# Cross-attention: VectorE's program without a loop, and the next batch's input statistics at the end of the batch in front

## What was changed

VectorE's hardware loop over passes 0 to 14 is written out as 15 passes of straight code; the other engines keep their loops. The statistics of the inputs move from the front of step 0 to the end of step 7 of the pass in front, behind that step's copies; those that pass 0 needs are taken ahead of the first scores. The order of everything else on VectorE stays. The two conditions on `b` are rewritten because `b` is now always a number.

```diff
@@ def input_normalised(b)
-                    if not isinstance(b, int):
+                    if b >= 0:
                         dve.wait_ge(keys_split.sem, keys_split.at(b - 1, n + 1))
@@ def take_part(b, n)
-                if not (isinstance(b, int) and n < WHOLES):
+                if not (b < 0 and n < WHOLES):
                     dve.wait_ge(low_ready.sem, low_ready.at(b, n + 1 - WHOLES))
...
-            steps = {0: [input_stats, v_part(V1, 1, 1), input_normalised], 1: [v_part(V1, 3, 1), residual_sum, x2_of],
+            def next_input_stats(b):
+                input_stats(b + 1)
+
+            steps = {0: [v_part(V1, 1, 1), input_normalised], 1: [v_part(V1, 3, 1), residual_sum, x2_of],
                      2: [part(0), part(1), part(2)], 3: [best_two, part(3), part(4)], 4: [list_places, part(5), part(6)],
-                     5: [part(7), part(8)], 6: [part(9), v_part(V0, 1, 0), part(10), spread_mask], 7: [part(11), v_part(V0, 3, 0)]}
+                     5: [part(7), part(8)], 6: [part(9), v_part(V0, 1, 0), part(10), spread_mask], 7: [part(11), v_part(V0, 3, 0), next_input_stats]}
...
             dve.wait_ge(weights_split, N_WEIGHTS + 1)
+            input_stats(0)
             probabilities_of(0, 0)
-            with dve.Fori(0, B - 1) as b:
+            for b in range(B - 1):
                 one_pass(b, steps, True)
             one_pass(B - 1, last, False)
```

## What the kernel has to compute

```python
heads, dim_head = (16, 64)
xn = layer_norm(x, g1, b1)                  # x: the context, 256 rows of 256
ln_lat = layer_norm(latents, g2, b2)        # latents: output of self-attention, 256 rows
q = ln_lat @ Wq
kv = jnp.concatenate([xn, ln_lat], axis=1) @ Wkv
k, v = jnp.split(kv, 2, axis=-1)
...
weight = jnp.einsum('bhld,bhnd->bhln', q * scale, k * scale)
weight = jnp.where(full_mask[:, None, None, :], weight, neg)
weight = jax.nn.softmax(weight.astype(jnp.float32), axis=-1).astype(q.dtype)
out = jnp.einsum('bhln,bhnd->bhld', weight, v)
return out.transpose(0, 2, 1, 3).reshape(b, l, heads * dim_head) @ Wout
```

## The kernel as it stood

| what | value |
|---|---|
| time, median of 3 runs | 2531.53 us (2530.78 to 2532.49) |
| profiled execution | 2529.97 us, span 2528.2 us |
| whole span: TensorE, VectorE, ScalarE, GpSimd busy | 91%, 74%, 68%, 42% |
| one pass, 708.00 to 790.50 us (82.50 us): TensorE, VectorE, ScalarE, GpSimd busy | 80.67, 58.39, 56.80, 33.26 us |
| granted TensorE clock in that pass | 1.00 |
| VectorE in that pass: start of the inputs' statistics, start of the V copy behind them | 726.12 us, 728.30 us |

### Its profile

How to read it: one execution, slowest core, us unless ns; L and a number is a source line. 1 busy time by engine, 2 the same in 40 slices (tenths; PEclk the granted TensorE clock), 3 DMA queues, 4 the chain that set the end, 5 groups by cost and what they waited for, 6 DMA issues and landing times. The chain is left out here.

```text
span 2528.2 us, 62593 instructions
## 1 busy us (share of the span) xinstructions
PE 2289.9 (91%) x18072; PEld 1962.0 (78%) x18072; DVE 1860.8 (74%) x5340; ACT 1712.1 (68%) x4375; POOL 1063.2 (42%) x1098
## 2 busy tenths in 40 slices
PE   6899999995999999999999999999996399999990
PEld 5787787774777877788778877887785399999990
DVE  6888888884776677667766776667764387878866
ACT  5788888883766676667666766676664376766752
POOL 4454555536333443344344434343332234444424
PEclk9999999997999999999999999999998699999995
DMA  7565555551000000000000000000000477777766
GB/s 200 136 137 132 128 132 133 130 125 39 18 18 9 9 17 18 17 2 17 18 18 1 17 17 18 9 9 17 18 9 5 150 236 232 235 243 226 240 207 208
DMA packets 161045, 224.40 MB, mean 89 GB/s; under 512 B 33920, under 2 KB 127744, under 8 KB 160640
## 3 DMA queue, kind: packets, MB, share of 16 engines
q1 hardware_dynamic: 151008, 202.42, 28.8%
q0 software_dynamic: 9664, 20.53, 2.4%
q10 hardware_dynamic: 224, 0.00, 0.0%
HBM read 140.15 MB, written 24.01 MB: 65 GB/s over the span
## 5 line engine op out<-in xcount | busy, mean ns | idle before, releaser
L1350 POOL TENSOR_TENSOR x_ox_lo<-x_ox,x_ox_hi 128x256 fp32r<-128x256 f32 x129 | 127.3, 987 | 518.4 <-ACT x_ox_hi L1461 518.4
L1453 ACT COPY x_pt<-x_work 128x512 f32<-128x512 f32 x512 | 263.0, 603 | 93.8 <-PE x_work L1925 93.7
L501 ACT ACTIVATE prob<-prob,low 128x128 f32<-128x128 f32 (+1 forms) x512 | 229.2, 451 | 55.5 <-DVE low L728 55.4
L1941 PE MATMUL x_av<-x_pt,x_vx 128*64 128x256 f32 x2064 | 252.8, 387 | 1.9 <-ACT x_pt L1453 1.9
L1447 ACT ACTIVATE wox<-wox,x_low 128x512 f32<-128x512 f32 x256 | 182.2, 713 | 72.1 <-DVE x_low L1651 72.1
L1343 POOL TENSOR_TENSOR x_k_lo<-x_whole,x_k_hi 128x512 fp32r<-128x512 f32 x128 | 164.3, 1284 | 140.7 <-ACT x_k_hi L1494 135.0
L1631 DVE COPY x_whole<-x_proj 128x512 f32<-128x512 f32 x192 | 132.5, 690 | 119.2 <-PE x_proj L1840 118.0
L1941 PEld LDWEIGHTS x_av<-x_pt,x_vx 128*64 128x64 f32 x2064 | 138.2, 137 | 104.0 <-issue 49.3
L2310 ACT ACTIVATE h_t<-h_bank,b_s 128x256 f32<-128x256 f32 x312 | 131.0, 471 | 105.7 <-PE h_bank L2502 96.7
L2502 PE MATMUL h_bank<-xg_hi,w_hi 128*128 128x256 f32 x624 | 177.8, 285 | 23.7 <-DVE xg_lo L2375 22.3
L2261 POOL DMA_INDIRECT expert_rows<-y_s,tokens x78 | 99.0, 1269 | 233.5 <-DVE y_s L2410 215.5
(11 more groups left out here) (310 smaller groups left out, 8151.4 us busy)
## 6 DMA issues: line engine op xcount, KB each, us to landing
w_s<-w SPq DMA_DIRECT2D x156, 512.0 KB, 4.8
k_parts<-k_hi SPq DMA_DIRECT2D x128, 128.0 KB, 2.4
q_parts<-q_hi SPq DMA_DIRECT2D x128, 128.0 KB, 2.4
k_parts<-pos_parts SPq DMA_DIRECT2D x128, 64.0 KB, 2.4
k_parts<-k_lo SPq DMA_DIRECT2D x64, 128.0 KB, 2.4
q_parts<-q_lo SPq DMA_DIRECT2D x64, 128.0 KB, 2.4
w_s<-expert_rows SPq DMA_DIRECT2D x16, 512.0 KB, 4.9
b_s<-b SPq DMA_DIRECT2D x39, 128.0 KB, 2.9
```

Source lines behind the costliest of these rows:

```text
L501: ins = nc.scalar.activation(s, s, ACT.Exp, bias=low[:, u, c:c + 1], scale=-1.0, accum_out=den[:, u, c:c + 1])
L1350: pool.tensor_tensor(ox_lo[:, m % 2, :], ox[:, m % 2, :], ox_hi[:, m % 2, :].bitcast(F32), ALU.subtract).then_inc(ox_ready.sem, 1)
L1453: nc.scalar.copy(pt[:, PT_AT + u % QUAD, :], work[u % QUAD][:, :]).then_inc(pt_taken.sem, 1)
L1941: ins = matmul(av[DH_X * o:DH_X * (o + 1), 0:S], vx[:, n, DH_X * h:DH_X * (h + 1)], pt[:, u:u + 3:2, n * P:(n + 1) * P], start=(n == 0), s ...
```

## Timing with the edit

New time over old: 0.9874, so faster.

The kernel took 2499.43 us (median of 4 runs, 2497.49 to 2501.75) against 2531.16 us for the kernel before in the same session: a ratio of 0.9874, with a 95% interval of 0.9857 to 0.9891. That is 31.7 us, or 1.3%, faster. The forecast was 2507 us with a range from 2502 to 2520, so the direction was right and the gain larger than the range allowed.

What follows compares the result with a forecast made beforehand. TensorE was taken to bound the stage, busy 80.67 of 82.50 us a pass. Its three waits, 10.3 + 9.5 + 5.1 = 24.9 us, would go, a little staying or returning: 2507 us, range 2502 to 2520.

Steps and rivals of the forecast that it cites:

- the three waits: TensorE in steps 0 to 2, waiting for x2, its transposed copy and the masked scores: all go, 10.3 + 9.5 + 5.1 = 24.9 us.
- the moved statistics: VectorE, step 0: 2.18 us of input statistics leave, so normalisation, next scores and residual sum start some 1.5 us earlier.
- A misread row: VectorE where the program leaves the loop: the same instruction starts 0.36 us after its release by TensorE.
- The other side: VectorE's straight code fetched late, two stops a pass without slack, 15 x 2 x 1.4 us against 25: 2549 us; slower 0.05.

## Afterwards

### Why the prediction was right about the direction and wrong about the size

**The main cause: VectorE's loop boundary.** At each turn of its loop, the jump from the end of the body back to its start, VectorE stood still for 2.76 and 0.79 us, and that lateness made TensorE, which bounds the stage, wait three times in the first steps of the pass: for the masked scores, for the normalised rows x2, and for their transposed copy. With the loop written out and nothing else changed the kernel took 2494.8 us instead of 2531.0, and a pass 79.99 us instead of 82.47, the same pass as after the whole change. With 3.3 us of plain VectorE work put where the stop had been, a pass took 82.02 us again. The prediction named the stop and the three waits, and said that all three would go; that was right. After the change TensorE's matmul rows show no wait in fourteen passes.

**The step that failed: the size of the three waits.** The sum took the idle time ahead of TensorE's matmul rows, 24.9 us in fourteen passes. The passes lost 34.5 us. The same three waits stand in the rows of TensorE's weight loads (PEld) with 34.0 us (kernel before, the stretch of 708 to 1862 us):

```profile
PEld x_proj L1840 <- ACT x_x_t L1465: 12.9, 14, 0.9
PEld x_proj L1824 <- issue: 12.8, 14, 0.9
PEld x_work L1925 <- issue: 8.3, 14, 0.9
```

One of these waits in both views, matmuls first:

```profile
740.50 0.28 PE L1877 MATMUL x_out_sum<-x_wox_lo,x_ox_hi 128*128 128x256 f32 x1
740.62 0.28 PE L1877 MATMUL x_out_sum<-x_wox_hi,x_ox_lo 128*128 128x256 f32 x1
741.65 0.63 PE L1824 MATMUL x_proj<-ident,x_x 128*128 128x128 f32 x4 [0.75 <-DVE x_x L1593]
```

```profile
740.51 0.19 PEld L1877 LDWEIGHTS x_out_sum<-x_wox_hi,x_ox_lo 128*128 128x128 f32 x1
741.62 0.42 PEld L1824 LDWEIGHTS x_proj<-ident,x_x 128*128 128x128 f32 x4 [0.92 <-issue]
```

Matmuls start 0.12 us apart, but each row lasts 0.28 us. While they follow each other the rows overlap and the surplus doesn't show; ahead of a wait, the last row runs on for 0.16 us into time that is lost. So each wait looks shorter than it is, and the lost part counts as busy: for the same work (8642 and 8640 matmuls) TensorE's busy time was 1129.60 us before and 1120.01 after. The weight loads have other gaps too, 100.3 us before and 100.4 after in the same stretch, which stood there with and without the three waits and are no loss. By the weight loads' rows the forecast would have been 2531.5 - 34.0 = 2497.5 us, or 2500.5 with the 3.0 us by which the start was longer (below); 2499.4 was measured. The Trainium skill, "Perfetto Trace Analysis", section "Summary: the profiler window per engine type", says that the end of a TensorE row is an estimate, and its opening warns against matmul busy time because matmuls are pipelined; the 9.6 us of busy time that went while only two of 8642 matmul rows did bear this out.

**A step with the wrong owner: the moved statistics.** The prediction put the earlier normalisation and the earlier x2 down to the 2.2 us of statistics that leave step 0. The times came about as it said (x2 started 1.8 us earlier against the V copy ahead of the turn, 1.5 were forecast; its two instructions took 1.77 us, not 2.57), but without the loop they come about with the statistics in place too: x2 then starts at the same 19.82 us behind that V copy (21.65 before). Ahead of the next V copy VectorE waits 0.98 us for TensorE where the statistics stand in front of it, and 1.24 us where they have left, so they sit in time that it has to spare. With the loop kept and only the statistics moved, the kernel took 2574.9 us, 44 us more than before, since the stop behind them was 5.18 us. The move is no part of the gain.

**What it left out: the start.** The statistics for pass 0 now stand ahead of the first scores, where TensorE has nothing else to do. The longest weight-load wait for these scores grew from 1.4 to 3.3 us (VectorE after the change):

```profile
636.86 0.74 DVE L1585 BATCH_NORM_STATS2 x_stat<-x_x_raw 128x6 f32<-128x256 f32 x2
...
638.79 0.25 DVE L1589 BATCH_NORM_AGGREGATE x_mv<-x_stat 128x2 f32<-128x6 f32 x2 [0.15 <-DVE x_stat L1585]
639.24 0.69 DVE L1651 CUSTOM_DVE_ANT_0 wox<-x_work,x_mask_add 128x512 f32<-128x512 f32 x1 [0.19 <-issue]
```

In this execution the granted clock was 0.72 in the 6 us behind it as well (640 to 646 us), worth an estimated 6 x 0.28 = 1.7 us, and the stretch from the first mask to the second took 117.0 us instead of 114.0; with the loop alone written out it took 113.3. With the loop kept and only the statistics moved, the wait grew to 3.3 us as well, but the clock behind it stayed at 1.00 (639 to 645 us) and the stretch took 114.35 us. So the longer wait alone costs some 0.4 to 1.1 us, and most of the 3.0 came with the clock, which fell behind this wait in one execution and not in the other. The medians with and without the moved statistics (2499.4 and 2494.8) differ by 4.6 us, in two sessions in which the kernel before took 2531.2 and 2531.0; how much of it is the start is not shown.

**A misread row.** The prediction says that outside the loop the first scores start 0.36 us after their release by TensorE. The 0.36 us are the time that VectorE had been idle, ended by that release. The sum doesn't use them.

**The other side didn't come.** The prediction feared that straight code, fifteen times as long, might be fetched late. VectorE's waits in the fourteen passes after the change show no idle time without a releaser.

### What to carry to other kernels

Size a wait of TensorE by the weight loads' rows, less the gaps that these show where nothing is waited for, or by the distance between starts ahead of it and elsewhere, and not by the idle time of the matmul rows, which here hid 9.6 of 34.5 us. A hardware loop's turn on an engine with slack on average can still cost time on the engine that bounds, if the first instructions behind the turn feed it: look for the "issue" gap behind the last instruction of the body. Where the loop must stay, put work without waits last in its body, and anything that waits for its own engine's results further ahead: 3.3 us of such work were free here, and 2.2 us of work with waits cost 3.2 us a pass, TensorE's lower clock behind the longer wait included. The rule rests on these two kernels.

### What the runs showed of the hardware

The turn of VectorE's loop is not a fixed stop. Behind a copy that had itself waited 3.44 us for TensorE it was 2.76 us and then 0.79; behind ten statistics without a wait it was none and then 0.29; behind statistics with waits among them it was 5.18 us. The queue that fetches instructions moved less when the loop was gone, though the program was longer (packets, MB, share of the DMA engines; the kernel before, then the kernel after):

```profile
q14 instruction: 121, 0.99, 0.1%
```

```profile
q14 instruction: 79, 0.65, 0.1%
```

The difference of 42 packets is 3 for each of the 14 turns; the two other kernels that kept the loop moved 121 as well, and the two others without it 79 and 80. The Trainium skill, "Runtime: NRT & Kernel Launch", section "Instruction fetch mechanics", says that a taken branch to code outside the small window that an engine holds has to fetch it by DMA before going on, while straight code is fetched ahead; the packet counts agree, and so do the packets' own times in the traces. At each turn three packets of 8192 bytes come some 2.4 us apart (us; the last column is what started behind a stop):

| kernel | last instruction that waited | packets | start behind the stop |
|---|---|---|---|
| before | V copy, 717.28 | 718.47, 720.88, 723.28 | 720.73 (first scores), 722.83 (third) |
| ten plain statistics ahead of the turn | V copy, 800.89 | 802.01, 804.40, 806.77 | 806.35 (third scores) |
| statistics with waits ahead of the turn | last statistics, 808.19 | 809.32, 811.72, 814.11 | 813.62 (first scores) |

Over all turns of these three traces the first packet comes 1.0 to 1.4 us behind the start of the last instruction that waited, whether or not plain work follows it; so plain work hides the fetch, and waits put it off. The instructions behind the stops start 2.2 to 2.3 us behind the first packet or 1.9 to 2.1 us behind the second. The kernels without the loop show no such group in the passes, but single packets some 39 us apart, and no stop. By these times the stop is the fetch. Why the first scores came with the first packet in the kernel before and only with the second behind the moved statistics, which makes about 2 us of the 5.18, is open.

TensorE's clock fell behind a wait of 3.70 us: in the kernel with only the statistics moved it stood at 0.50, the 1.2 GHz level, from 816 to 818 us and was back at 1.00 by 820. Behind a wait of 2.88 us ahead of the first pass it fell in one execution (0.50 from 642 to 644 us after the whole change) and stayed at 1.00 in another (the kernel with only the statistics moved). The waits of under a microsecond in the kernel before left it at 1.00.
